# Edge stage of a graph network: message inputs summed in PSUM over three pairs of banks, transposes sharing one bank

## What was changed

Three pairs of product banks take the place of two. The add writes its result into the product's PSUM banks in place of the gathered tile, ReLU and `m_lo` read it there, and the banks come free after `m_lo` rather than after the add; the gathered tile comes free after the add. The banks for the transposed attributes (two before) and the turned group sums (one before) become one bank; the group sum keeps one. On TensorE the product and the sum of a step now stand ahead of its transposes and of the turned window.

```diff
--- before.py
+++ after.py
@@ -42,6 +42,7 @@
 GB = 5
 EB = 4
 MB = 3
+QB = 3
 
 
 
@@ -262,7 +263,8 @@
         bank = [ps[:, b * D:(b + 1) * D] for b in range(8)]
         psA = [ps[:, 0:3 * D], ps[:, 3 * D:6 * D]]
         psT = [bank[6], bank[7]]
-        psQ = [ps[:, 0:2 * D], ps[:, 2 * D:4 * D]]
+        psQ = [ps[:, 2 * j * D:2 * (j + 1) * D] for j in range(QB)]
+        psR, psE = bank[6], bank[7]
 
         names = """idx_zero idx_loaded x_loaded const ends_made tables ends_bcast tile_tables
             reach_made reach_T tab_ready tab2_ready hot_ready hot_used counts_done counts_out ln_stats ln_sqrt ln_ready
@@ -273,7 +275,7 @@
             r_done r_sum r_made n_done n_hn n_mul n_bias n_sum n_made z_done z_sum z_gate z_diff z_mul
             z_base z_out dve_chain pool_chain gate_bias n_bias_loaded""".split()
         S = {n: ctx.enter_context(nc.semaphore("s_" + n)) for n in names}
-        of_edges = "keys_made ea_T ea_hi ea_lo q_done q_used m_hi m_lo apart_made hot_made summed R_out R_T R_added".split()
+        of_edges = "keys_made ea_T ea_hi ea_lo q_done m_in m_hi m_lo apart_made hot_made summed R_out R_T R_added".split()
         S.update((n, ctx.enter_context(nc.semaphore("s_" + n))) for n in of_edges)
         ea_loaded = [ctx.enter_context(nc.semaphore(f"s_ea_loaded{j}")) for j in range(EB)]
         p_gathered = [ctx.enter_context(nc.semaphore(f"s_p_gathered{j}")) for j in range(GB)]
@@ -446,7 +448,7 @@
                 for n in range(NPAIR):
                     b = n % GB
                     if n >= GB:
-                        pool.wait_ge(S["m_lo"], n - GB + 1)
+                        pool.wait_ge(S["m_in"], n - GB + 1)
                     for j in range(tiles_of(n)):
                         pool.indirect_dma_start(
                             out=gathered[b][:, j * D:(j + 1) * D], out_offset=None, in_=p_table[:, :],
@@ -606,14 +608,14 @@
                 act.wait_ge(S["ea_T"], q + 1)
                 if q >= 2:
                     act.wait_ge(S["q_done"], 2 * q - 2)
-                act.activation(eaT_hi[q % 2][:, 0:w], psT[q % 2][:, 0:w], ACT.Copy).then_inc(S["ea_hi"], 1)
+                act.activation(eaT_hi[q % 2][:, 0:w], psE[:, 0:w], ACT.Copy).then_inc(S["ea_hi"], 1)
 
             def relu_messages(n):
-                act.wait_ge(S["q_used"], n + 1)
+                act.wait_ge(S["m_in"], n + 1)
                 if n >= MB:
                     act.wait_ge(S["summed"], n - MB + 1)
                 w = D * tiles_of(n)
-                act.activation(m_hi[n % MB][:, 0:w], gathered[n % GB][:, 0:w], ACT.Relu).then_inc(S["m_hi"], 1)
+                act.activation(m_hi[n % MB][:, 0:w], psQ[n % QB][:, 0:w], ACT.Relu).then_inc(S["m_hi"], 1)
 
             def distances(n):
                 if n:
@@ -632,7 +634,7 @@
                 act.wait_ge(S["summed"], min(GP * (g + 1), NPAIR))
                 if g >= 2:
                     act.wait_ge(S["R_T"], g - 1)
-                act.activation(Rtmp[g % 2][:, :], bank[4], ACT.Copy).then_inc(S["R_out"], 1)
+                act.activation(Rtmp[g % 2][:, :], psR, ACT.Copy).then_inc(S["R_out"], 1)
 
             make_h2(0)
             make_h2(1)
@@ -946,22 +948,22 @@
                 dve.wait_ge(S["ea_hi"], q + 1)
                 if q >= 2:
                     dve.wait_ge(S["q_done"], 2 * q - 2)
-                dve.tensor_tensor(eaT_lo[q % 2][:, 0:w], psT[q % 2][:, 0:w], eaT_hi[q % 2][:, 0:w].bitcast(f32),
+                dve.tensor_tensor(eaT_lo[q % 2][:, 0:w], psE[:, 0:w], eaT_hi[q % 2][:, 0:w].bitcast(f32),
                                   ALU.subtract).then_inc(S["ea_lo"], 1)
 
             def add_gathered(n, w):
                 dve.wait_ge(S["q_done"], n + 1)
                 dve.wait_ge(p_gathered[n % GB], w * gathers_of(n % GB) + 32 * (n // GB) + 16 * tiles_of(n))
                 k = D * tiles_of(n)
-                dve.tensor_tensor(gathered[n % GB][:, 0:k], psQ[n % 2][:, 0:k], gathered[n % GB][:, 0:k], ALU.add)\
-                   .then_inc(S["q_used"], 1)
+                dve.tensor_tensor(psQ[n % QB][:, 0:k], psQ[n % QB][:, 0:k], gathered[n % GB][:, 0:k], ALU.add)\
+                   .then_inc(S["m_in"], 1)
 
             def lo_of_messages(n):
                 dve.wait_ge(S["m_hi"], n + 1)
                 if n >= MB:
                     dve.wait_ge(S["summed"], n - MB + 1)
                 w = D * tiles_of(n)
-                dve.scalar_tensor_tensor(m_lo[n % MB][:, 0:w], gathered[n % GB][:, 0:w], 0.0,
+                dve.scalar_tensor_tensor(m_lo[n % MB][:, 0:w], psQ[n % QB][:, 0:w], 0.0,
                                          m_hi[n % MB][:, 0:w].bitcast(f32),
                                          ALU.max, ALU.subtract).then_inc(S["m_lo"], 1)
 
@@ -973,7 +975,7 @@
                 if g:
                     dve.wait_ge(S["R_added"], g)
                 o = Racc[:, :, bass.ds(base, P)]
-                dve.tensor_tensor(o, bank[5].rearrange("p (k n) -> p k n", k=KC), o, ALU.add)\
+                dve.tensor_tensor(o, psE.rearrange("p (k n) -> p k n", k=KC), o, ALU.add)\
                    .then_inc(S["R_added" if g < NG - 1 else "R_all"], 1)
 
             def diagonal(c):
@@ -1280,22 +1282,25 @@
                 pairs = range(2 * q, min(2 * q + 2, NPAIR))
                 for n in pairs:
                     pe.wait_ge(ea_loaded[n % EB], 16 * (n // EB + 1))
-                if q >= 2:
-                    pe.wait_ge(S["ea_lo"], q - 1)
+                if q >= 1:
+                    pe.wait_ge(S["ea_lo"], q)
+                turned = (2 * q - 3 - 2) // GP
+                if turned > 0:
+                    pe.wait_ge(S["R_added"], turned)
                 for n in pairs:
                     for j in range(tiles_of(n)):
                         k = 2 * (n % 2) + j
-                        last = pe.transpose(psT[q % 2][:, k * P:(k + 1) * P], ea[n % EB][:, j, :], ident[:, :])
+                        last = pe.transpose(psE[:, k * P:(k + 1) * P], ea[n % EB][:, j, :], ident[:, :])
                 last.then_inc(S["ea_T"], 1)
 
             def multiply_edges(n):
                 q = n // 2
                 hi, lo = (t[q % 2][:, n % 2 * 2 * P:(n % 2 + 1) * 2 * P] for t in (eaT_hi, eaT_lo))
                 pe.wait_ge(S["ea_lo"], q + 1)
-                if n >= 2:
-                    pe.wait_ge(S["q_used"], n - 1)
+                if n >= QB:
+                    pe.wait_ge(S["m_lo"], n - QB + 1)
                 for j in range(tiles_of(n)):
-                    o, e = psQ[n % 2][:, j * D:(j + 1) * D], slice(j * P, (j + 1) * P)
+                    o, e = psQ[n % QB][:, j * D:(j + 1) * D], slice(j * P, (j + 1) * P)
                     pe.matmul(o, hi[:, e], W1b_hi[:, :], start=True, stop=False)
                     pe.matmul(o, hi[:, e], W1b_lo[:, :], start=False, stop=False)
                     last = pe.matmul(o, lo[:, e], W1b_hi[:, :], start=False, stop=True)
@@ -1309,17 +1314,16 @@
                     pe.wait_ge(S["R_out"], g)
                 for j in range(tiles_of(n)):
                     h = hot[n % MB][:, j * P:(j + 1) * P]
-                    pe.matmul(bank[4], h, m_hi[n % MB][:, j * D:(j + 1) * D], start=i == 0 and j == 0, stop=False)
-                    last = pe.matmul(bank[4], h, m_lo[n % MB][:, j * D:(j + 1) * D],
+                    pe.matmul(psR, h, m_hi[n % MB][:, j * D:(j + 1) * D], start=i == 0 and j == 0, stop=False)
+                    last = pe.matmul(psR, h, m_lo[n % MB][:, j * D:(j + 1) * D],
                                      start=False, stop=i == PAIRS_OF[g] - 1 and j == tiles_of(n) - 1)
                 last.then_inc(S["summed"], 1)
 
             def turn_window(g):
                 pe.wait_ge(S["R_out"], g + 1)
-                if g:
-                    pe.wait_ge(S["R_added"], g)
+                pe.wait_ge(S["ea_lo"], min((GP * (g + 1) + 6) // 2, NQUAD))
                 for b in range(KC):
-                    last = pe.transpose(bank[5][:, b * P:(b + 1) * P], Rtmp[g % 2][:, b * P:(b + 1) * P], ident[:, :])
+                    last = pe.transpose(psE[:, b * P:(b + 1) * P], Rtmp[g % 2][:, b * P:(b + 1) * P], ident[:, :])
                 last.then_inc(S["R_T"], 1)
 
             def job_h2(n):
@@ -1356,17 +1360,16 @@
                 transpose_edges(1)
                 multiply_edges(0)
                 for n in range(NPAIR):
+                    if n + 1 < NPAIR:
+                        multiply_edges(n + 1)
+                    if n >= 2:
+                        sum_messages(n - 2)
                     if n % 2 and (n + 3) // 2 < NQUAD:
                         transpose_edges((n + 3) // 2)
-                    if n + 1 < NPAIR:
-                        multiply_edges(n + 1)
                     if n >= GP + 2 and (n - 2) % GP == 0:
                         turn_window((n - 2) // GP - 1)
-                    if n >= 2:
-                        sum_messages(n - 2)
                 sum_messages(NPAIR - 2)
                 sum_messages(NPAIR - 1)
```

(1 more changed line is left out.)

## The program it belongs to

```python
def _L1_gnn_ref(h, edge_index, edge_attr, W1, b1, W2, b2, ...):
    src, dst = (edge_index[0], edge_index[1])
    m_in = jnp.concatenate([h[src], edge_attr], axis=1)
    m = jax.nn.relu(m_in @ W1.T + b1) @ W2.T + b2
    agg = jax.ops.segment_sum(m, dst, num_segments=h.shape[0])
    gi = agg @ W_ih.T + b_ih
    gh = h @ W_hh.T + b_hh
...
    h_new = (1.0 - z) * n + z * h
    bn = gamma * (h_new - run_mean) * jax.lax.rsqrt(run_var + BN_EPS) + beta
    return h + bn

h = jnp.maximum(_layernorm(x, axis=-1), 0.0)
x = x + _L0_gnn_ref(h, edge_index, ...)      # two mean-aggregating layers
h = jnp.maximum(_layernorm(x, axis=-1), 0.0)
x = x + _L1_gnn_ref(h, edge_index, edge_attr_128, ...)
```

## The kernel as it stood

| | |
|---|---|
| time, median of 3 (lowest to highest) | 895.01 us (894.48 to 895.9) |
| the profiled execution: its time, its span | 893.71 us, 891.9 us |
| granted TensorE clock, mean share | 0.986 |
| busy over the span: PE, DVE, ACT, POOL | 93%, 64%, 37%, 30% |
| ReLU of messages, L616 (ACT), x84 | 88.6 us, mean 1054 ns |
| `m_lo`, L964 (DVE), x84 | 101.4 us, mean 1208 ns |
| product, L1299 to L1301 (PE), 3 x 167 | 72.0, 67.0 and 66.9 us |
| message sum, L1312 and L1313 (PE), 2 x 167 | 67.9 and 66.4 us |

### One profiled run, no edit

How to read it: one execution, slowest core, us unless ns; L and a number is a source line. 1 busy time by engine, 2 the same in 40 slices (tenths; PEclk the granted TensorE clock), 3 DMA queues, 4 the chain that set the end, 5 groups by cost and what they waited for, 6 DMA issues and landing times.

```text
span 891.9 us, 14898 instructions
## 1 busy us (share of the span) xinstructions
PE 830.5 (93%) x5345; PEld 683.5 (77%) x5345; DVE 571.6 (64%) x983; ACT 328.4 (37%) x636; POOL 271.7 (30%) x237
## 2 busy tenths in 40 slices
PE   2999999999999999897999999999979899999994
PEld 1989999888888888676776776776757788788883
DVE  4889999363223344665898998998984621232587
ACT  2521212312113100242877787787773321111110
POOL 1000000000000000224777777777750000144453
PEclk9999999999999999998999999999999999999998
DMA  6201001001001121266877777777750110110243
GB/s 202 53 0 48 1 0 48 1 1 48 1 1 60 36 83 37 79 240 215 240 214 228 222 228 227 221 234 217 232 175 24 48 29 18 48 48 3 80 142 127
DMA packets 56580, 92.68 MB, mean 104 GB/s; under 512 B 6133, under 2 KB 27881, under 8 KB 56527
## 3 DMA queue, kind: packets, MB, share of 16 engines
q0 software_dynamic: 13360, 43.79, 16.9%
q1 hardware_dynamic: 37598, 37.82, 13.4%
q10 hardware_dynamic: 5568, 10.36, 3.3%
HBM read 81.53 MB, written 10.42 MB: 103 GB/s over the span
## 4 chain that ended last, share of the span: by engine, by line
PE 55%; POOL 21%; issue 15%; DVE 6%; DMA 3%; DVEq 0%; ACT 0%; SPq 0%; POOLq 0%; ACTq 0%
PE ps L1174 29%; POOL gathered L451 20%; PE ps L1207 12%; PE ps L1167 3%; PE ps L1248 3%; PE ps L1247 3%; PE ps L1387 2%; DMA gathered<-p_table,srcI 2%; DMA p_table<-va 1%; DVE m_lo L964 1%; PE ps L1212 1%; PE ps L1346 1%; PE ps L1201 1%; DVE RT_lo L1054 0%; DVE ta L1064 0%
## 5 line engine op out<-in xcount | busy, mean ns | idle before, releaser
L451 POOL DMA_INDIRECT gathered<-p_table,srcI x167 | 195.5, 1171 | 60.5 <-issue 59.9
L438 POOL TENSOR_TENSOR xt<-x,h 128x512 f32<-128x512 f32 x10 | 13.1, 1323 | 384.1 <-ACT h L596 384.1
L1207 PE MATMUL ps<-hot_dst,hot_src 128*128 128x128 f16 x1830 | 115.9, 222 | 4.4 <-DVE hot_src L847 4.4
L956 DVE TENSOR_TENSOR gathered<-ps,gathered 128x1024 f32<-128x1024 f32 x84 | 101.6, 1210 | 24.0 <-DMA gathered<-p_table,srcI 20.2
L1207 PEld LDWEIGHTS ps<-hot_dst,hot_src 128*128 128x128 f16 x1830 | 104.9, 99 | 10.0 <-DVE hot_src L847 8.1
L616 ACT ACTIVATE m_hi<-gathered 128x1024 fp32r<-128x1024 f32 x84 | 88.6, 1054 | 56.2 <-DVE gathered L956 56.0
L964 DVE SCALAR_TENSOR_TENSOR m_lo<-gathered,m_hi 128x1024 fp32r<-128x1024 f32 x84 | 101.4, 1208 | 0.0
L847 DVE TENSOR_SCALAR hot_src<-iota,srcF 128x1280 f16<-128x1280 f16 x183 | 100.1, 547 | 0.0
L1299 PE MATMUL ps<-W1b_hi,eaT_hi 128*128 128x512 f32 x167 | 72.0, 431 | 12.1 <-DVE gathered L956 11.4
L1248 PE MATMUL ps<-u_lo,AT_r 128*128 128x512 f32 x200 | 77.8, 389 | 0.0
L1247 PE MATMUL ps<-u_hi,AT_r 128*128 128x512 f32 x200 | 77.8, 389 | 0.0
(11 more groups left out here) (224 smaller groups left out, 1632.0 us busy)
## 6 DMA issues: line engine op xcount, KB each, us to landing
ea<-in_edge_attr SPq DMA_DIRECT2D x83, 128.0 KB, 3.7
stage<-in_L_gnn_W_hh SPq DMA_DIRECT2D x3, 1024.0 KB, 5.2
stage<-in_L_gnn_W_ih SPq DMA_DIRECT2D x3, 1024.0 KB, 5.0
gathered<-p_table,srcI POOLq DMA_INDIRECT x167, 4.2
h_stash<-h ACTq DMA_DIRECT2D x10, 256.0 KB, 4.0
p_table<-va ACTq DMA_DIRECT2D x10, 256.0 KB, 3.8
xh_stash<-xt SPq DMA_DIRECT2D x10, 256.0 KB, 8.8
te<-h_stash SPq DMA_DIRECT2D x10, 256.0 KB, 2.8
```

Source lines behind the costliest of these rows:

```text
L451: pool.indirect_dma_start(out=gathered[b][:, j * D:(j + 1) * D], out_offset=None, in_=p_table[:, :], in_offset=bass.IndirectOffsetOnAxis(a ...
L956: dve.tensor_tensor(gathered[n % GB][:, 0:k], psQ[n % 2][:, 0:k], gathered[n % GB][:, 0:k], ALU.add)\
L1207: pe.matmul(A[:, s * P:(s + 1) * P], hot_src[j][:, s * P:(s + 1) * P], hot_dst[j][:, :], start=False, stop=False)
```

## Forecast, written ahead of the run

The prediction took a loop through TensorE, ScalarE and VectorE to bound the edge stage at 3.40 us per step instead of GpSimd's 2.94: 83 x 0.46 = 38 us, plus about 1 us at its start, giving 934 us, range 920 to 944.

## Timing with the edit

The edit cost 4.5% of the run time.

| | before | after |
|---|---|---|
| time, median (lowest to highest) | 895.33 us (894.48 to 895.9) | 935.79 us (934.28 to 936.13) |
| ratio, 95% interval | | 1.0449 (1.0431 to 1.0468) |
| span of the profiled execution | 891.9 us | 933.6 us |
| granted TensorE clock | 0.986 | 0.989 |
| first add to last add of the edge stage | 424.1 to 667.3 us | 424.6 to 709.6 us |

The change made the kernel 4.5% slower; 934 us was forecast. The whole difference of the spans, 41.7 us, lies between the first and the last add: 243.1 us before, 284.9 us after. What comes behind the last add takes 224.6 and 224.0 us.

The account below looks back on a forecast made before the run.

Parts of the forecast that it names:

- this loop: Edge stage, over two steps: product, sum, transposes, ScalarE's and VectorE's split parts, add and `m_lo`; 6.55 us before handovers.
- it takes both parts: Edge stage: product n+1 waits for `m_lo` of pair n-2, and transposes stand behind product and message sum, closing a loop.
- 6.8 us for two steps: Edge stage: pieces of 6.55 us plus five handovers give 6.8 us per two steps, 3.40 per step.
- The five handovers of 0.05 us each: Between the pieces of the edge-stage loop: about 0.05 us each, an estimate, taking 6.55 us to 6.8 us.
- 3.40 us per step: Edge stage: the loop's pace per step after the change, in place of GpSimd's 2.94 us, over 83 steps.
- the gathered tiles, free after the add instead of after `m_lo`, are worth nothing: GpSimd's gather buffers in the edge stage: freeing them earlier gains nothing, as nobody waited for them.
- the gather's 1171 ns as its cost: GpSimd's gathers in the edge stage: 167 cost 195.5 us with 60.5 us idle, setting the pace before.
- The strongest way to the other side: Edge stage: transposes run far enough ahead of VectorE, gathers keep 2.94 us, time stays at 895 us; same 0.04.

## Afterwards

### Why the prediction was right

The main cause of the 4.5% loss is a loop through three engines that the change closed. TensorE's product of edge attributes now waits for `m_lo`, VectorE's low part of the messages, because the messages lie in its PSUM banks until then. The attribute transposes were put behind this product and the message sum. ScalarE takes the high part of the transposes and VectorE the low part, ahead of VectorE's next add and `m_lo`. One turn takes 6.78 us for two steps (a step is one pair of tiles), where two steps took 5.86 us in the mean.

- Right, the mechanism: the prediction named this loop, piece by piece: product, sum, transposes, high part, low part, add, `m_lo`. The timeline after the change shows that its pieces follow each other with gaps of 0.14 us ahead of the product and 0.03 us ahead of each of the two parts. With only the transposes put first again, as they were, the kernel took 880.91 us (0.9858 of before). With TensorE's program left as changed and the two users of the transposes, ScalarE and VectorE, moved later, it took 882.4 us (0.9874). Either opens the loop from another side, and both keep the third pair of banks, their hold until `m_lo` and the shared bank, the second TensorE's new order too; so none of these makes the loss by itself.
- Right, that it takes both parts: with the product free to start after the add (sum in SBUF, gathered tile free after `m_lo`, all else of the change kept) the ratio was 1.007. TensorE's new order on the kernel before, without the new banks, gave 1.0159, and there 11.5 of the 14 us lie in longer gathers. Together the two parts cost 4.5% and more, since one effect of the change is a gain.
- Right, the size of one turn: 6.8 us for two steps was forecast and 6.78 us measured. The five handovers of 0.05 us each in that sum stood in no row; the trace after has 0.14, 0.03 and 0.03 us, 0.20 us in place of 0.25.
- Partly luck, that 934 us and 935.79 us are so close. The prediction had no term for the double steps that turn a group sum: there TensorE's sum waits 1.7 us for ScalarE's copy (21.5 us in 13 waits) and VectorE waits for the turned sum (15.7 us in 13). Part of that falls into time that the loop has anyway, so such a double step takes 7.43 us, 0.65 us more than a plain one; there are 12 between the third and the 81st add, 7.8 us together. Against them stand the first two and the last three steps, in which the loop is not closed: they took 3.8 us less than 3.40 us per step gives.
- Right as far as it goes, that the gathered tiles, free after the add instead of after `m_lo`, are worth nothing as nobody waited for them: with the transposes first and the sum in SBUF, GpSimd waited 0.3 us in all for a tile. Missed beside it: the prediction took the gather's 1171 ns as its cost, and with the sum in PSUM the gathers' row fell by 37 us (195.5 to 158.1 us). With the loop open that sets the time: transposes first, the kernel took 880.91 us with the sum in PSUM and 894.81 us with it in SBUF, 0.9858 and 1.0015 of before. So the change holds a gain of about 14 us and a loss of about 53 us (from 0.9858 to 1.0449 of before), and the sum is what was timed. The prediction saw only the loss; its time held because a loop of 6.78 us hides the faster gathers: GpSimd waits 86.1 us for the add there.
- Wrong, in a first test of the mechanism: moving VectorE's low part alone one step later was expected to open the loop. It took 944.41 us (1.0569). VectorE's wait for the high part fell from 50.1 to 4.3 us, and 56.6 us of waiting for the ReLU took its place, as ScalarE's program still had the high part, and with it the wait for the transposes, ahead of the ReLU.

The strongest way to the other side, that the transposes run ahead of VectorE so that no loop closes, is what the kernel with the transposes put first again does. The prediction saw rightly that the order of the change has no place for it.

### What to carry to other kernels

When a buffer's release moves to a later operation, walk the new ring of waits once round through every engine's program order, add the durations, and divide by the number of steps one turn advances; if that is longer than the step that sets the pace now, the stage takes the ring's time. Work that others wait for (here 0.6 us of transposes) belongs ahead of a wait in its engine's program, and its first user behind the work it does not feed; a user on one engine that is moved alone leaves the branch through the other engine closed. And a change may hold a gain that a second part of it hides: time each part alone before both are dropped.

### What the runs showed of the hardware

In these kernels a gather on GpSimd that begins while VectorE runs an `m_lo` with both inputs in SBUF is held until that `m_lo` ends. In the kernel before, `m_lo` read the gathered tile and `m_hi`, both in SBUF. Two timelines of before, GpSimd's in the stretch and VectorE's:

```profile
506.09 0.95 POOL L451 DMA_INDIRECT gathered<-p_table,srcI  x1 [0.30 <-issue]
...
507.34 1.30 POOL L451 DMA_INDIRECT gathered<-p_table,srcI  x1 [0.31 <-issue]
...
508.95 1.97 POOL L451 DMA_INDIRECT gathered<-p_table,srcI  x1 [0.30 <-issue]
```

```profile
506.61 1.21 DVE L964 SCALAR_TENSOR_TENSOR m_lo<-gathered,m_hi 128x1024 fp32r<-128x1024 f32 x1
...
508.88 1.21 DVE L964 SCALAR_TENSOR_TENSOR m_lo<-gathered,m_hi 128x1024 fp32r<-128x1024 f32 x1
```
